# One perceiver block: value products of two chunks in one block in the last pair, nine buffers of exponentials there, and another order in the last norm

### What is the reference?

```python
def xattn(x, context, prompt, w_prompt, w_img, w_q, w_k, w_v, w_out, b_out):
    q = x @ w_q
    prompt_ctx = jnp.broadcast_to(prompt @ w_prompt, (b, NUM_PROMPT, TCD))
    ctx = jnp.concatenate([context, prompt_ctx, x @ w_img], axis=1)      # 4416 keys
    qh, kh, vh = split(q), split(ctx @ w_k), split(ctx @ w_v)            # 8 heads of 64
    attn = jax.nn.softmax(jnp.einsum('bhid,bhjd->bhij', qh, kh) * SCALE, axis=-1)
    out = jnp.einsum('bhij,bhjd->bhid', attn, vh)
    return out.transpose(0, 2, 1, 3).reshape(b, n, INNER) @ w_out + b_out

x = x + xattn(_layernorm(x), ...)
x = x + attn(_layernorm(x), ...)      # 16 heads of 16, low rank, rotary, causal
x = x + ffn(_layernorm(x), ...)       # base network, and the top 2 of 8 experts by their weights
```

### What does the change do?

In the last pair the value products come in five blocks (`BLOCKS`), three of which hold two chunks, in the place of eight blocks of one chunk; the scores of two chunks then stand behind one another. The exponentials of the last pair have nine buffers: the five of before, and four in the place where the context stood, which is free when the last keys are made (`kp_done`). The sum of the denominators of the pair before (`spread_den`) stands one chunk earlier. When the heads of the self-attention are normalised, one multiplication takes the place of two, with the rows of `w_c` brought into the matching order on the host. The last norm goes by the function that the other norms use, so that both row tiles' statistics come ahead of both tiles' scaling. The number of `keep_busy` products around it rises from 3, 10 and 5 to 10, 5, 16, 2 and 5, into bank 2 in the place of bank 1. Not shown in the diff below: `exponentials(u)` stands wherever `ering[u % RING]` stood, `den_out_of_bank` moves with `spread_den`, and a semaphore goes that nothing needs any more.

```diff
@@ -69,6 +69,7 @@
 PE_QUADS = (2, 5)
 SUMMED = [p * NU + j for p in range(PAIRS) for j in range(NU) if p + 1 < PAIRS or j // 2 not in (*PE_QUADS, NCH - 1)]
 
+BLOCKS = {1: (0,), 3: (1, 2), 5: (3, 4), 7: (5, 6), 8: (7,)}
 BY_SCALAR, BY_VECTOR = (0, 2, 3, 5, 6, 7, 8), (1, 4, 9)
 DIRECT = {p * NU + 2 * g for p in (0, 2) for g in (1, 3, 5, 7)}
 VG = [(_jt, min(_jt + 2, JT)) for _jt in range(0, JT, 2)]
@@ -181,8 +182,20 @@
         negr = at("negr", [P, P], F32R)
         gsel = at("gsel", [P, XD], F32)
         RING = 5
+        LAST_SLOT = (CC * 2 * I + ICH * C) * 4
+        LATE_SHIFT = (PAIRS - 1) * NU - RING - 4
         ering_at = base + top[0]
         ering = [at(f"ering{i}", [P, 2, 2, T], F32) for i in range(RING - 1)] + [ering_last]
+        late = [nc.alloc_sbuf_tensor_at(f"late{i}", [P, 2, 2, T], F32, offset=ks_at + 4 * LAST_SLOT + 4096 * i) for i in range(4)]
+        assert c_at <= ks_at + 4 * LAST_SLOT and ks_at + 4 * LAST_SLOT + 4096 * len(late) <= c_at + KEYS * 4
+
+        def exponentials(u):
+
+            j = u - (PAIRS - 1) * NU
+            if j < 0 or j % (RING + len(late)) >= len(late):
+                return ering[(u if j < 0 else j % (RING + len(late)) + LATE_SHIFT) % RING]
+            return late[j % (RING + len(late))]
+
         den = at("den", [P, 512], F32)
         pvs = at("pvs", [P, T], F32)
         rden = at("rden", [P, T], F32)
@@ -417,7 +430,7 @@
                 if ahead:
                     takes_looks(p + 1, next_chunk(g), 1)
                 takes_scores(p * NU + 2 * g + 1)
-                if not ahead and g == 2:
+                if not ahead and g == 1:
                     takes(("den", p - 1), den_kept, p)
         quads_free = last_use[6]
         for i, b in enumerate((0, 1, 2, 3), 6):
@@ -452,7 +465,11 @@
 
         def place_free(engine, u):
 
-            m = u - RING
+            j = u - (PAIRS - 1) * NU
+            if 0 <= j < len(late):
+                engine.wait_ge(kp_done, PAIRS * NCH)
+                return
+            m = u - RING - (len(late) if j >= 0 else 0)
             if m in SUMMED:
                 engine.wait_ge(pv_done, pv_to(m))
                 engine.wait_ge(summed, summed_to(m))
@@ -1064,7 +1081,7 @@
                         look_max(p + 1, next_chunk(g), 1)
                     if p and 3 <= g < 7:
                         invert(p - 1, g - 3)
-                    if not ahead and g == 7:
+                    if not ahead and g == NCH - 1:
                         den_copy()
                     if ahead:
                         look_max(p + 1, next_chunk(g), 2)
@@ -1123,12 +1140,10 @@
                 dve.wait_ge(y2_done, i + 1)
                 link(dve.transpose(yt[:, qt, :, :].rearrange("p b j -> p (b j)"), bank[YB[qt]][:, :]))
                 link(dve.reciprocal(rdy[:, qt, :], yt[:, qt, :, AD]))
-                heads = yt[:, qt, :, 0:AD].rearrange("p (a b k) d -> p b a k d", a=2, b=2)
-                sums = rdy[:, qt, :].rearrange("p (a b k j) -> p b a k j", a=2, b=2, j=1).broadcast_to([P, 2, 2, 4, AD])
-                beside = yc[:, qt, :, :].rearrange("p (a k) (b d) -> p b a k d", a=2, b=2)
-                dve.tensor_tensor(beside[:, 0], heads[:, 0], sums[:, 0], ALU.mult).then_inc(beside_ready, 1)
-                link(dve.tensor_tensor(beside[:, 1], heads[:, 1], sums[:, 1], ALU.mult))
-                dve.wait_ge(beside_ready, i + 1)
+                heads = yt[:, qt, :, 0:AD].rearrange("p (b k) d -> p b k d", b=2)
+                sums = rdy[:, qt, :].rearrange("p (b k j) -> p b k j", b=2, j=1).broadcast_to([P, 2, 8, AD])
+                beside = yc[:, qt, :, :].rearrange("p k (b d) -> p b k d", b=2)
+                link(dve.tensor_tensor(beside, heads, sums, ALU.mult))
                 dve.transpose(y2[:, qt, :, :].rearrange("p g q -> p (g q)"), yc[:, qt, :, :].rearrange("p b j -> p (b j)")).then_inc(y2_ready, 1)
 
             rotary(1)
@@ -1152,15 +1167,7 @@
             normalise_heads(0)
             normalise_heads(1)
 
-            for i, tt in enumerate(tile_order(2)):
-                dve.wait_ge(o2_done, i + 1)
-                link(dve.tensor_tensor(xs[:, tt, :], bank[O2[tt]][:, 0:C], xs[:, tt, :], ALU.add))
-                link(dve.bn_stats(st[:, tt, :], xs[:, tt, :]))
-                dve.bn_aggr(ag[:, tt, :], st[:, tt, :]).then_inc(ln_ready, 1)
-                dve.wait_ge(sd_ready, TT * 2 + i + 1)
-                link(dve.reciprocal(rs[:, tt:tt + 1], sd[:, tt:tt + 1]))
-                dve.tensor_scalar(xn[:, tt, :], xs[:, tt, :], ag[:, tt, 0:1], rs[:, tt:tt + 1],
-                                  ALU.subtract, ALU.mult).then_inc(xn_ready, 1)
+            layernorm(2, xs, xn, added=(bank[O2[0]], bank[O2[1]]), added_done=o2_done)
             for i in range(TT):
                 dve.wait_ge(xh_ready, (1, len(TURNED))[i])
                 dve.tensor_tensor(turned_part(xl, i, 0, CC), turned_bank(i, 0, CC), turned_part(xh, i, 0, CC).bitcast(F32),
@@ -1460,20 +1467,27 @@
                     pe.wait_ge(vp_out, len(VG) + jt // 2 + 1)
                 for h in range(2):
                     d0 = (p % 2) * P + h * XD
-                    ins = mm(PV[64 * h:64 * h + 64, 0:T], v[0:r, jt, d0:d0 + XD], ering[u % RING][0:r, h, t, :],
+                    ins = mm(PV[64 * h:64 * h + 64, 0:T], v[0:r, jt, d0:d0 + XD], exponentials(u)[0:r, h, t, :],
                              start=(jt == 0), stop=(jt == JT - 1))
                 ins.then_inc(pv_done, 1)
 
             def attend_chunk(p, c):
-
                 for jt in tiles_of(c):
                     attend(p, jt)
-                if p == PAIRS - 1 and c in PE_QUADS:
+
+            def attend_chunks(chunks):
+
+                p = PAIRS - 1
+                for c in chunks:
+                    attend_chunk(p, c)
+                for c in chunks:
+                    if c not in PE_QUADS:
+                        continue
                     if c == PE_QUADS[0]:
                         pe.wait_ge(*quads_free)
                     for t in tiles_of(c):
                         r, g = rows_of(t), t % 4
-                        ins = mm(DEN[32 * g:32 * g + 32, :], ones[0:r, 0:32], ering[(p * NU + t // 2) % RING][0:r, :, t % 2, :],
+                        ins = mm(DEN[32 * g:32 * g + 32, :], ones[0:r, 0:32], exponentials(p * NU + t // 2)[0:r, :, t % 2, :],
                                  start=(c == PE_QUADS[0]), stop=(t == max(i for q in PE_QUADS for i in tiles_of(q) if i % 4 == g)))
                     ins.then_inc(quad_done, 1)
 
@@ -1525,10 +1539,10 @@
                     if ahead:
                         looks(p + 1, next_chunk(g), 1)
                     scores(u + 1)
-                    if g == 2 and not ahead:
+                    if g == 1 and not ahead:
                         spread_den(p - 1)
-                    if g and not ahead:
-                        attend_chunk(*before(p, g))
+                    if not ahead and g in BLOCKS:
+                        attend_chunks(BLOCKS[g])
             spread_quads()
             finish_pair()
 
@@ -1662,6 +1676,7 @@
             outputs2(2)
             pe.wait_ge(wc_in, 16)
             for i, tt in enumerate(tile_order(2)):
+                keep_busy(bank[2], (10, 5)[i])
                 pe.wait_ge(y2_ready, i + 1)
                 for g in range(AG // 2):
                     ins = mm(bank[O2[tt]][:, 0:C], y2[:, tt, g, :], wc[:, g, :], start=(g == 0), stop=(g == AG // 2 - 1))
@@ -1669,12 +1684,12 @@
 
 
             for i, tt in enumerate(tile_order(2)):
-                keep_busy(bank[1], (3, 10)[i])
+                keep_busy(bank[2], (16, 2)[i])
                 pe.wait_ge(xn_ready, TT * 2 + i + 1)
                 for ct in range(CC):
                     ins = pe.transpose(XT[i][:, ct * P:(ct + 1) * P], xn[:, tt, ct * P:(ct + 1) * P], ident[:, :])
                 ins.then_inc(xt_done, 1)
-            keep_busy(bank[1], 5)
+            keep_busy(bank[2], 5)
 
             def gate_up(e):
                 for i in range(ICH):
@@ -1765,7 +1780,7 @@
         "w_k": two_parts(g["L0_xattn_w_k"]), "w_v": two_parts(g["L0_xattn_w_v"]), "w_out": g["L0_xattn_w_out"], "b_out": g["L0_xattn_b_out"],
         "wdT0": heads_by_parity(g["L0_attn_Wq_down"]), "wdT1": heads_by_parity(g["L0_attn_Wk_down"]), "wdT2": g["L0_attn_Wv_down"].T,
         "up0": g["L0_attn_Wq_up_c"], "up1": g["L0_attn_Wq_up_e"], "up2": g["L0_attn_Wk_up_c"],
-        "up3": g["L0_attn_Wk_up_e"], "up4": g["L0_attn_Wv_up"], "w_c": g["L0_attn_Wc"].reshape(2, 2, 4, AD, C).transpose(2, 1, 3, 0, 4).reshape(P, AG // 2, C),
+        "up3": g["L0_attn_Wk_up_e"], "up4": g["L0_attn_Wv_up"], "w_c": g["L0_attn_Wc"].reshape(2, 2, 4, AD, C).transpose(2, 0, 3, 1, 4).reshape(P, AG // 2, C),
         "gate_w": g["L0_ffn_gate_w"], "base_wgu": g["L0_ffn_base_wgu"], "base_wd": g["L0_ffn_base_wd"],
         "exp_wgu": g["L0_ffn_exp_wgu"], "exp_wd": g["L0_ffn_exp_wd"],
         "rope": rope_tables(),
```

(14 more changed lines are left out.)

### Where does the old version spend its time?

One profiled execution on the slowest core, in us unless ns is written; L12 is line 12 of the kernel. 1 busy time (PEld: TensorE's weight loads), 2 busy tenths in 40 slices (PEclk: granted clock), 3 DMA queues, 4 the chain that ended last, 5 costly groups with the idle time before them and its releaser, 6 DMA issues.

```text
span 419.6 us, 9151 instructions
## 1 busy us (share of the span) xinstructions
PE 407.9 (97%) x3611; PEld 330.9 (79%) x3611; DVE 325.7 (78%) x608; ACT 239.7 (57%) x463; POOL 175.0 (42%) x106
## 2 busy tenths in 40 slices
PE   8999999999999999999999999999799999999997
PEld 7787767676678787776666766677699999999997
DVE  5589688888876888768997776557559899998883
ACT  5776464445545545454455766526477947767650
POOL 1566008888575666348887698206000000000000
PEclk9999999999999999999999999999989999999999
DMA  6962000000000000010003000797004626650000
GB/s 209 278 189 62 0 2 2 2 2 0 2 2 2 1 2 2 2 51 2 2 2 102 2 2 2 278 377 243 2 0 150 209 72 215 215 211 1 2 2 25
DMA packets 19737, 30.63 MB, mean 73 GB/s; under 512 B 2480, under 2 KB 16048, under 8 KB 19696
## 3 DMA queue, kind: packets, MB, share of 16 engines
q1 hardware_dynamic: 19616, 29.79, 21.3%
q0 software_dynamic: 80, 0.26, 0.2%
HBM read 29.79 MB, written 0.26 MB: 72 GB/s over the span
## 4 chain that ended last, share of the span: by engine, by line
PE 90%; DVE 4%; ACT 2%; POOL 1%; issue 1%; DVEq 0%; POOLq 0%
PE bank L1463 15%; PE bank L1448 12%; PE bank L1353 11%; PE bank L1330 7%; PE bank L1701 6%; PE bank L1702 6%; PE bank L1706 6%; PE bank L1363 4%; PE bank L1723 3%; PE bank L1724 3%; PE bank L1726 3%; PE bank L1557 2%; PE bank L1338 2%; ACT v L710 1%; PE bank L1280 1%
## 5 line engine op out<-in xcount | busy, mean ns | idle before, releaser
L963 DVE TENSOR_REDUCE mx<-bank 128x1 f32<-128x512 f32 (+1 forms) x144 | 87.5, 658 | 17.5 <-PE bank L1363 17.2
L1019 DVE TENSOR_TENSOR ering<-bank,mb 128x512 f32<-128x512 f32 (+1 forms) x128 | 79.4, 664 | 20.6 <-PE bank L1448 15.9
L761 ACT ACTIVATE ering<-ering 128x512 f32<-128x512 f32 (+1 forms) x128 | 74.3, 614 | 22.4 <-DVE ering L1019 22.3
L627 POOL TENSOR_TENSOR esum<-esum,ering 128x1024 f32<-128x1024 f32 (+1 forms) x32 | 74.4, 2325 | 15.4 <-ACT ering L761 12.8
L627 POOL TENSOR_TENSOR esum_odd<-esum_odd,ering 128x1024 f32<-128x1024 f32 (+1 forms) x26 | 61.1, 2350 | 24.2 <-ACT ering L761 22.7
L1463 PE MATMUL bank<-ering,v 128*64 128x256 f32 (+1 forms) x560 | 69.1, 386 | 0.0
L1448 PE MATMUL bank<-qh,ks 64*128 64x256 f32 (+1 forms) x560 | 63.5, 287 | 0.9 <-DVE ering L1019 0.8
L716 ACT ACTIVATE ks<-bank 128x512 fp32r<-128x512 f32 (+1 forms) x36 | 20.8, 576 | 67.3 <-PE bank L1353 67.1
L1448 PEld LDWEIGHTS bank<-qh,ks 64*128 64x128 f32 (+1 forms) x560 | 48.3, 184 | 9.3 <-issue 7.9
L1463 PEld LDWEIGHTS bank<-ering,v 128*64 128x64 f32 (+1 forms) x560 | 36.9, 136 | 23.3 <-issue 5.7
L1701 PE MATMUL bank<-xh,gu_l 128*128 128x256 f32 x180 | 48.2, 289 | 0.0
(11 more groups left out here) (230 smaller groups left out, 812.3 us busy)
## 6 DMA issues: line engine op xcount, KB each, us to landing
wgu<-exp_wgu SPq DMA_DIRECT2D x8, 1408.0 KB, 6.8
wd<-exp_wd SPq DMA_DIRECT2D x8, 640.0 KB, 7.3
wdt_s<-wdT SPq DMA_DIRECT2D x2, 1024.0 KB, 7.2
wgu<-base_wgu SPq DMA_DIRECT2D x1, 1408.0 KB, 6.6
raw<-ctxT SPq DMA_DIRECT2D x4, 256.0 KB, 3.5
raw<-ctxT SPq DMA_DIRECT2D x2, 512.0 KB, 5.4
wdk<-wdT SPq DMA_DIRECT2D x1, 1024.0 KB, 5.2
wd<-exp_wd SPq DMA_DIRECT2D x16, 64.0 KB, 7.1
```

Of the source, the lines that this page charges most:

```text
L627: pool.tensor_tensor(acc_e, acc_e, ering[n % RING][0:r, :, part, :], ALU.add).then_inc(summed, 1)
L761: act.activation(e, e, ACT.Exp, scale=XD ** -0.5).then_inc(e_ready, 1)
L963: dve.tensor_reduce(mx[:, k, c:c + 1], bank_at["look", p, c, k][:, 0:keys_of(c)], AX_X, ALU.max).then_inc(pr_max, 1)
L1019: dve.tensor_tensor(ering[u % RING][0:r, h, 0:n, :], bank_at["scores", u, h][0:r, 0:n * T].rearrange("p (n t) -> p n t", n=n), top_of, ALU ...
```

### How fast was the old version?

| what | us |
|---|---|
| time, median of 3 runs | 420.61 |
| time of the profiled execution | 422.17 |
| span of the profiled execution | 419.6 |
| TensorE (PE) busy | 407.9 (97%) |
| VectorE (DVE) busy | 325.7 (78%) |
| ScalarE (ACT) busy | 239.7 (57%) |
| GpSimd (POOL) busy | 175.0 (42%) |
| PE's share of the chain that ended last | 90% |

### Faster or slower?

Run time stayed within half a per cent, down by 0.27%.

The changed kernel takes 420.12 us in the median of 18 runs (419.98 to 420.27), the kernel before 420.8 us in 18 runs beside them (420.53 to 422.32). The ratio is 0.9973, with a 95% interval of 0.9965 to 0.9981, so that the change makes the kernel faster by 0.27%. That is 1.1 us in the mean, a third of the 3.3 us that were forecast, and 0.7 us in the median.

What follows compares the result with a forecast made beforehand. The prediction took TensorE to bound the kernel in the last pair. Its terms, 1.0 + 0.7 + 0.1 + 1.6 = 3.4 us (1.8 us if the clock's fall stays), led to 417.3 us, between 416.5 and 419.1 us.

Steps and rivals of the forecast that it cites:

- Three switches between scores and value products saved: Last pair: five value blocks in the place of eight save three round trips of 0.34 us, 1.0 us.
- next to no new waits behind nine buffers: Last pair: nine buffers let four score units run ahead, with next to no new waits expected.
- the value block gives VectorE time to catch up: Last pair: the value block behind four score units, near 3.5 us, lets VectorE catch up.
- its way to end slower: Last pair: six banks make three bursts wait 0.7 us each; clock fall lasts twice as long; 422 us; slower 0.03.
- The waits for the square roots covered: Last norm: both tiles' statistics first cover VectorE's waits of 0.36 us for each tile's square root, 0.7 us.
- one multiplication for two: Self-attention heads: one multiplication in the place of two saves perhaps 0.1 us in all.
- The fall of the clock goes: Behind the last norm: extra unread products fill TensorE's gaps and remove the clock's fall, 1.6 us, chance 3 in 4.

### Why was the prediction right in direction and wrong in size?

The main cause of the measured gain is the last norm's new order, with numbers of unread products that fit it, and the one multiplication for the heads: at full clock and with the same unread products they take 0.75 us off the stretch from the output projection to the feed-forward layer. In the mean the falls of the clock add about 0.5 us, since the new unread products remove them: with these alone changed none of ten executions had a mean clock under 0.999, and 12 of the 19 of before beside them had 0.995 or 0.996. The last pair gives nothing. Neither the order nor the numbers gave that alone: with the unread products alone changed the executions without a fall stayed where they were (420.83 and 420.85 us), and with the norm's order alone changed the kernel took 423.17 us, against 420.94 us for the kernel before beside it. With the heads, the norm and the unread products changed alone the kernel took 419.87 us, against a median of 420.7 us for the kernel before beside it, and with the last pair changed alone it gained nothing (three executions of ten at 420.71 to 420.87 us, the others near 422.1 us).

**Three switches between scores and value products saved, 1.0 us, and next to no new waits behind nine buffers: this step failed in its second half.** The new waits cost 1.15 us. The saving is real. With the banks of the last pair cleared sooner in both orders, which leaves out the second head's maximum, the kernel with two chunks in a block took 418.46 us and that with one chunk in a block 419.42 us. With the whole subtraction it is eaten up. Six of TensorE's output banks hold three units of scores, two a unit, and the fourth unit of a burst (the four units of two chunks, behind one another) needs the first unit's. By rows of the kernel before, a burst's first unit is ready 0.19 + 0.72 = 0.91 us after it starts, VectorE needs 1.29 us for the two subtractions that clear its banks, and TensorE wants the banks at 0.19 + 3 x 0.72 = 2.35 us. With some 0.14 us of hand-over each way (measured: VectorE starts 1.05 us into the burst) the banks come at about 2.48 us: 0.13 us late. And a stop of 0.13 us costs more than itself, as the unit behind it takes 0.98 us and not 0.72 us. Together it is 0.38 us in each of three bursts, 1.15 us against the 1.0 us saved, and the difference is most of the 0.24 us by which the last pair is longer in the trace. With the banks cleared sooner the three bursts took 3.06, 3.06 and 3.07 us in the place of 3.45 us, so the wait and the 0.26 us behind it are the banks' doing. I had asked whether the value block gives VectorE time to catch up, and it does (VectorE had been idle for 1.43 us when the burst's first unit came). What counted was how soon the first unit comes back, not how far behind VectorE is. The six banks stood in the prediction only as its way to end slower, at 0.7 us a burst; they cost 0.38 us a burst, and the sum had them at nothing.

Of the switches, the Trainium skill's page "TensorEngine Tiling (Array Packing)", section "Key Properties", says that changing the tiling mode, which is how the array is cut into tiles, drains TensorE. The scores are 64 rows high and the value products 128, and the trace agrees with 0.15 us one way and 0.19 us the other. Of the stops, the Trainium skill's page "TensorE: Matmul & The Clock Gate", section "Step-by-step: what each phase is for", says that in a stream the drain of one product overlaps the fill of the next. The trace is in line with that, with 0.26 us more for the first unit behind a stop; no run shows what these 0.26 us are made of.

**The waits for the square roots covered, 0.7 us, and one multiplication for two, 0.1 us: right.** They gave 0.60 and 0.14 us; 0.24 us of the covered waits come back as a new wait for the second tile's product. At full clock and with the same unread products, from the output projection to the first feed-forward product took 41.37 us with the old order and 40.62 us with the new: 0.75 us.

**The fall of the clock goes, 1.6 us: right about the trace, wrong about the time, and this step failed too.** With the unread products alone changed the granted clock was 1.0 from 306 to 310 us, and the slower executions went but for one in ten. The fall cost 1.4 us in the trace (from the first feed-forward product to the end 113.29 us with it and 111.88 us without it). But the 1.6 us were taken off the median, and the median held no such fall. The profiled execution of before took 422.17 us, its median 420.61 us, and both numbers were known from the times and the profile of before. Eleven of 18 executions were near 420.8 us and seven near 422.1 us, and the profiled one, with the costly fall, is like the latter. The worth of removing it is 1.35 us times 7 of 18, 0.5 us in the mean, and nothing in the median.

The terms as measured: -0.75 us for norm and heads and +0.24 us for the last pair take the quicker executions from 420.77 to about 420.26 us; measured are 420.12 us, and the last 0.14 us are not explained. With the fall's share of 0.5 us the mean falls by 1.0 us; measured are 1.15 us (421.27 to 420.12). The range of 416.5 to 419.1 us missed, since even its upper end, 1.5 us under the median, needs the pair's 1.0 us or the clock's 1.6 us.

### What carries over to other kernels?

Compare the profiled execution's time with the median before a row of the trace is given a price: a stretch that the median's executions don't have is worth its cost times its frequency. When a producer is let run further ahead, count the slots of every resource between it and its consumer, and ask when the first slot of the burst comes back; nine buffers in one memory help little behind six banks in another. And unread products that hold the clock are part of the order around them: moved work wants their numbers chosen anew. Ten of them fitted between the two tiles' transposes in the old order, which stood 1.98 us apart, and took 1.31 us. With the norm's order alone changed they took 2.38 us at half the clock and held the second tile's transposes up by 2.1 us; that run took 423.17 us, and the kernel before 420.94 us beside it.

### What did the runs show of the hardware that was not expected?

The same program gets its fall of the clock in some executions and not in others, at a place that varies. Of the 39 executions of the kernel before whose mean clock is recorded, 22 show 0.995 or 0.996; twelve of them took 421.8 us or more and ten 420.6 to 421.1 us, so that a fall need not cost anything. TensorE was busy for 4.92 us of the 8 us from 297.5 to 305.5 us in the kernel before, for 7.08 us with the new unread products alone, where none of ten executions had a mean clock below 0.999, and for 7.81 us in the changed kernel, where none of 18 had. In the two traces with the old norm's order that show it the clock was down in the stretches behind 306 us, and in the one with the new order and the old unread products from 302 us on. The Trainium skill, "TensorE: Matmul & The Clock Gate", section "What's actually happening", says that the monitor's window is free-running and doesn't reset when the kernel starts, so that the place varies from run to run; the two groups of times are in line with that, though no run here shows it. Why nine of ten executions were lengthened by a fall with the norm's order alone, against about a third of those of before, stays open.

In a stream of half-height products a stop of 0.13 us cost TensorE 0.38 us: the unit behind it took 0.97 or 0.98 us in the place of 0.72 us, in all three bursts.
